# Keys, values and the first MLP norm computed inside Mamba's token loop; first attention scores between the last down blocks

**Trace summary.** How to read it: one execution, slowest core, us unless ns; L and a number is a source line. 1 busy time by engine, 2 the same in 40 slices (tenths; PEclk the granted TensorE clock), 3 DMA queues, 4 the chain that set the end, 5 groups by cost and what they waited for, 6 DMA issues and landing times.

```text
span 1110.9 us, 18531 instructions
## 1 busy us (share of the span) xinstructions
PE 968.1 (87%) x5676; PEld 759.9 (68%) x5677; DVE 526.5 (47%) x1253; ACT 438.0 (39%) x908; POOL 332.4 (30%) x272
## 2 busy tenths in 40 slices
PE   0889898899859998798978789989999999999995
PEld 0445464554626666576767678879889889899994
DVE  7777777886553332766767674412112112112111
ACT  0443526253212222456454445334334334343342
POOL 1151532515101111544655553512122121221221
PEclk9999999998979999799999999999999999999998
DMA  9999900000000000000111602754552554444221
GB/s 330 306 280 285 259 2 1 1 0 1 1 0 1 0 0 1 1 1 19 41 39 41 206 26 74 231 158 94 168 139 43 160 145 112 122 114 115 39 39 24
DMA packets 82736, 100.48 MB, mean 90 GB/s; under 512 B 7040, under 2 KB 76160, under 8 KB 82688
## 3 DMA queue, kind: packets, MB, share of 16 engines
q1 hardware_dynamic: 72464, 86.04, 26.5%
q0 software_dynamic: 10224, 13.83, 7.0%
HBM read 53.92 MB, written 45.94 MB: 90 GB/s over the span
## 4 chain that ended last, share of the span: by engine, by line
PE 52%; DVE 17%; DMA 12%; issue 8%; POOL 5%; ACT 4%; DVEq 0%; POOLq 0%; SPq 0%; ACTq 0%
PE ps L1775 12%; PE ps L1764 10%; DMA out_x<-scr 9%; PE ps L1623 5%; PE ps L1631 5%; DVE reg L491 4%; PE ps L1728 2%; PE ps L1575 2%; PE ps L1560 2%; DMA scr<-slots 2%; DVE scr L814 2%; PE ps L1718 2%; PE ps L1707 1%; POOL slots L1394 1%; PE ps L1551 1%
## 5 line engine op out<-in xcount | busy, mean ns | idle before, releaser
L1285 ACT ACTIVATE reg<-ps,bup 128x128 f32<-128x128 f32 x440 | 161.2, 367 | 250.9 <-PE ps L1764 221.3
L1775 PE MATMUL ps<-r,reg 128*128 128x256 f32 x880 | 210.4, 382 | 1.8 <-DVE scr L863 1.6
L1764 PEld LDWEIGHTS ps<-scr,r 128*128 128x128 f32 x1760 | 205.4, 192 | 6.1 <-issue 3.3
L1764 PE MATMUL ps<-scr,r 128*128 128x128 f32 x1760 | 206.7, 275 | 1.7 <-issue 1.6
L1431 POOL DMA_INDIRECT out_x<-scr x55 | 86.3, 1568 | 326.0 <-DVE scr L863 223.1
L1775 PEld LDWEIGHTS ps<-r,reg 128*128 128x128 f32 x880 | 159.4, 191 | 20.4 <-DVE scr L863 3.1
L843 DVE COPY scr<-ps 128x256 f32<-128x256 f32 x56 | 23.8, 425 | 197.9 <-PE ps L1754 197.9
L1385 POOL TENSOR_TENSOR scr<-scr,smx 128x616 f32<-128x616 f32 x64 | 78.2, 1222 | 96.5 <-DVE smx L819 91.2
L1728 PE MATMUL ps<-reg,scr 128*128 128x128 f32 x640 | 83.9, 280 | 1.1 <-DVE scr L827 1.1
L1728 PEld LDWEIGHTS ps<-reg,scr 128*128 128x128 f32 x640 | 79.7, 197 | 4.0 <-issue 2.3
L860 DVE TENSOR_TENSOR scr<-ps,bdn 128x256 f32<-128x256 f32 x55 | 23.4, 425 | 114.9 <-POOLq L1436 73.1
(11 more groups left out here) (257 smaller groups left out, 1390.5 us busy)
## 6 DMA issues: line engine op xcount, KB each, us to landing
slots<-scr SPq DMA_DIRECT2D x12, 2421.0 KB, 26.2
r<-in_Wup SPq DMA_DIRECT2D x16, 1024.0 KB, 5.8
r<-in_Wdown SPq DMA_DIRECT2D x16, 1024.0 KB, 8.5
scr<-slots SPq DMA_DIRECT2D x56, 134.5 KB, 2.1
X<-in_x SPq DMA_DIRECT2D x4, 512.0 KB, 6.0
out_x<-X SPq DMA_DIRECT2D x4, 512.0 KB, 3.2
bdn<-in_bdown SPq DMA_DIRECT2D x16, 128.0 KB, 8.1
ctxR<-in_ctxR SPq DMA_DIRECT2D x1, 1280.0 KB, 9.3
```

Of the source, the lines that this page charges most:

```text
L1285: A(eT[:, m, :], bank(2 + m % 4, TW), ACT.Gelu, bias=bup[s][:, m:m + 1]).then_inc(S["d_gel"], 1)
L1764: ins = mm(bank(2 + m % 4, TW), wup[s][:, c, m * P:(m + 1) * P], xT[:, c, :], start=(c == 0), stop=(c == KB - 1))
L1775: ins = mm(ps[:, 6 + r, 0:D], eT[:, m, r * P:(r + 1) * P], wdn[s][:, m, :], start=(m == 0), stop=(m == HB - 1))
```

**Timings so far.**

| what | value |
|---|---|
| time, median of 3 (lowest, highest) | 1112.42 us (1111.64, 1115.47) |
| the profiled execution: time / span | 1112.79 us / 1110.9 us |
| busy over the span | PE 968.1 us (87%), DVE 526.5 (47%), ACT 438.0 (39%), POOL 332.4 (30%) |
| PE busy, 295 to 320 us | 13.88 us of 25.00, granted clock 0.82 |
| PE busy, 320 to 443 us | 120.23 us of 123.00, granted clock 0.97 |
| PE busy, 443 to 600 us | 131.21 us of 157.00, granted clock 0.95 |
| PE busy, 600 to 1110 us | 468.64 us of 510.00, granted clock 0.99 |
| MLP down, PE L1631 | 57.9 us for 16 tiles |
| a step's scores on DVE: add the mask L814, row maximum L819 | 795 ns each, 64 times each |

**Computes.**

```python
x = x + _L0_attn_ref(_layernorm(x))          # Mamba2 block, then an MLP, each with its own norm inside
x = x + _L0_xattn_ref(_layernorm(x), ctx_1024, ctx_1024, ...)   # 16 heads over 154 context rows, masks
x = x + _L0_ffn_ref(_layernorm(x), ...)      # 12 experts, top 3
...
# _L0_attn_ref
x = x + _mamba2(_layernorm(x, ln1_w, ln1_b), ...)
x = x + gelu(_layernorm(x, ln2_w, ln2_b) @ fc_w.T + fc_b) @ proj_w.T + proj_b
...
# _L0_xattn_ref; keys and values come from ctx_1024 alone and depend on no token of x
k = ctx_1024 @ Wk.T + bk
v = ctx_1024 @ Wv.T + bv
out = softmax(mask(q @ k.T / 4)) @ v @ Wo.T + bo
```

**Change tried.** Keys move to the head of Mamba's group 1 and go to PSUM banks 0 and 6; ACT, instead of DVE, keeps them with bias and head mask in one step. The folded bias `bo` goes there too. The values of batch 0 and 1 move to the heads of groups 2 and 3 and are copied by ACT over `ctxR`; POOL spreads them into `vone` after Mamba. In Mamba's last group DVE takes the row statistics of MLP group 0, ACT makes the norm, PE turns it and DVE keeps it ahead of the root mean square of Mamba's output. ACT takes the MLP's standard deviation as Ln and Exp instead of Sqrt and DVE's reciprocal. Attention's statistics are taken in two halves of 8 tiles instead of 12 and 4. Its first norm, transposes, query and scores stand between the last down tiles.

```diff
 # DVE, last Mamba group (in the tile loop, where other groups call row_norm)
+                        elif j == 0:
+                            for jj in range(TG):
+                                c(dve.bn_stats(st[:, jj, :], HR[:, jj, :]))
+                        elif j == 1:
+                            f()
+                            moments(0, TG).then_inc(S["b_var"], 1)
+                        else:
+                            dve.wait_ge(S["b_std"], 1 + 1)
...
+                            STT(hnb[:, :], mean[:, 0:TG], -1.0, rstd[:, 0:TG], ALU.mult, ALU.mult).then_inc(S["b_nb"], 1)
                     main(j)
                 if g + 1 < NG:
                     row_turned(g + 1)
+                else:
+                    mlp_turned(0)
...
 # DVE, last MLP group and attention's start
+            att_shifted(0, slice(0, NT // 2))
+            dve.wait_ge(S["b_nT_ps"], KB * NG + 1)
+            for j in range(TG):
+                att_norm(0, j)
+            block_stats(NG - 2)
+            mlp_residual(NG - 1, 0)
+            mlp_residual(NG - 1, 1)
+            att_scores(0, 0)
+            att_scores(0, 1)
+            mlp_residual(NG - 1, 2)
+            att_scores(0, 2)
+            att_scores(0, 3)
+            mlp_residual(NG - 1, 3)
             block_stats(NG - 1)
             f()
-            moments(NT - TG, TG).then_inc(S["c_var"], 1)
...
+            moments(NT // 2, NT // 2).then_inc(S["c_var"], 1)
...
 # ACT, head of a Mamba group, ahead of and behind the copy of xs
+                    if j == 0 and g == 1:
+                        keys_kept()
+                    if j == 0 and g > 1:
+                        values_kept(g - 2, 0)
+                        values_kept(g - 2, 1)
                     act.wait_ge(S["xT_ps"], i + 1 + 1)
                     A(xs[s], bank(4), ACT.Copy).then_inc(S["xs_ready"], 1)
+                    if j == 0 and g > 1:
+                        values_kept(g - 2, 2)
...
+                def keys_kept():
+                    act.wait_ge(S["kb_ready"], 1 + 1)
+                    for k in range(KB):
+                        act.wait_ge(S["k_ps"], k + 1 + 1)
+                        for h in range(2):
+                            ins = A(kbd[:, k, :, h * S2:(h + 1) * S2], ps[:, 6 * k, 0:B * S2].rearrange("p (b n) -> p b n", b=B),
+                                    ACT.Identity, bias=kb2[:, k, h:h + 1], scale=headmask[:, h:h + 1])
+                        ins.then_inc(S["kv_ev"], 1)
...
 # POOL, after Mamba
+            pool.wait_ge(S["kv_ev"], KB + 3 * B + 1)
+            pool.memset(vone[:, :, :, :, :, DK + 1:], 0.0)
+            for b in range(B):
+                values_spread(b)
...
 # PE, head of a Mamba group, behind c_ps
+                if g == 1:
+                    pe.wait_ge(att_in, 9 * 16)
+                    for m in range(KB):
+                        for k in range(KB):
+                            ins = mm(ps[:, 6 * m, 0:B * S2], wk[:, k, m * P:(m + 1) * P], ctxT[:, k, :], start=(k == 0), stop=(k == KB - 1))
+                        ins.then_inc(S["k_ps"], 1)
+                if g > 0:
+                    pe.wait_ge(S["op_ready"], TG * g + 1)
...
+                if g > 1:
+                    for kc in range(KC):
+                        for k in range(KB):
+                            ins = mm(ps[:, (0, 6, 1)[kc // 2], kc % 2 * D:(kc % 2 + 1) * D], ctxR[:, k, g - 2, kc, :], wv[:, k, :],
+                                     start=(k == 0), stop=(k == KB - 1))
+                        if kc % 2 == 1 or kc == KC - 1:
+                            ins.then_inc(S["v_ps"], 1)
...
 # PE, end of the last Mamba group
                 if g + 1 < NG:
                     row_turn(g + 1)
+                else:
+                    pe.wait_ge(S["b_n"], 1 + 1)
+                    pe.wait_ge(S["e_ready"], NT + 1)
+                    for k in range(KB):
+                        for j in range(TG):
+                            ins = pe.transpose(ps[:, 2 + k, j * P:(j + 1) * P], nrm[:, j, k * P:(k + 1) * P], ident)
+                        ins.then_inc(S["b_nT_ps"], 1)
                 out_turn(TG - 1)
...
 # PE, between Mamba and the MLP: the products for keys, values and bo are gone, and with them
-            pe.wait_ge(S["k_flat"], KB + 1)
-            turn_group("b_n", "b_nT_ps", 0)
-
-            pe.wait_ge(S["v_flat"], KC * B + 1 + 1)
...
 # PE, last down tiles
-            for j in range(TG):
-                mlp_down(NG - 1, j)
-                if 1 <= j < 1 + KB:
-                    att_turn(0, j - 1)
+            for k in range(KB):
+                att_turn(0, k)
+            mlp_down(NG - 1, 0)
             att_query(0)
+            mlp_down(NG - 1, 1)
             pe.wait_ge(S["kv_ready"], 1 + 1)
-            for u in (0, 2):
-                att_scores_pair(0, u)
+            att_scores_pair(0, 0)
+            mlp_down(NG - 1, 2)
+            att_scores_pair(0, 2)
+            mlp_down(NG - 1, 3)
             att_group(0, 1, None)
```

More of the change, by code:

```diff
@@ L115, in build @@
         rstd = sb("rstd", [P, NT])
+        kb2 = sb("kb2", [P, KB, 2])
+        hnb = sb("hnb", [P, TG])
         la = sb("la", [P, NT])
@@ L175, in build @@
         rsum = sb("rsum", [P, AH])
-        kTs = [cut(B * S2) for _ in range(KB)]
         gnb = cut(TG)
@@ L225, in build @@
         ytok = cut(SUB).bitcast(U32)
-        assert at[0] >= SPAN
+        at[0] = max(at[0], SPAN)
         padrow = cut(RW)
@@ L466, in row_turned, with mlp_turned @@
                     TS(nT[:, k, :], bank(2 + k), col("ln1w", k), col("ln1b", k), ALU.mult, ALU.add).then_inc(S["nT_ready"], 1)
+            def mlp_turned(g):
+                for k in range(KB):
+                    dve.wait_ge(S["b_nT_ps"], KB * g + k + 1 + 1)
+                    TS(nT[:, k, :], bank(2 + k if g == 0 else k), col("ln2w", k), col("ln2b", k), ALU.mult, ALU.add).then_inc(S["b_nT"], 1)
             def dt_raw(g):
@@ L577, in _ @@
                 dve.wait_ge(S["z_act"], TG * g + TG + 1)
+                if g == 1:
+                    rbo = rowv[:, RO["bo"]:RO["bo"] + D]
+                    dve.wait_ge(S["bo_ps"], 1 + 1)
+                    TT(rbo, rbo, ps[:, 1, 0:D], ALU.add).then_inc(S["bo_ready"], 1)
                 before(0)
@@ L589, in _ @@
                     row_turned(g + 1)
+                else:
+                    mlp_turned(0)
+                if g == 0:
+                    TT(kb2[:, :, :], colv[:, CO["bk"]:CO["bk"] + KB].unsqueeze(2).to_broadcast([P, KB, 2]),
+                       headmask[:, 0:2].unsqueeze(1).to_broadcast([P, KB, 2]), ALU.mult).then_inc(S["kb_ready"], 1)
                 dve.wait_ge(S["ss_ready"], TG * g + TG + 1)
@@ L627, in mlp_norm @@
                     c(ins) if j < TG - 1 else ins.then_inc(S["b_n"], 1)
[L629 to L632, removed]
             def mlp_residual(g, j):
@@ L648, in block_stats, with mlp_group @@
                     c(dve.bn_stats(st[:, ds(i, 1), :].squeeze(1), X[:, ds(i, 1), :].squeeze(1)))
[L650 to L655, removed]
-                    f()
-                    moments(0, NT - TG).then_inc(S["c_var"], 1)
+            def mlp_group(g):
+                mlp_stats(g + 1)
+                if g > 0:
+                    block_stats(g - 1)
+                if g == NG - 2:
+                    f()
+                    moments(0, NT // 2).then_inc(S["c_var"], 1)
+                mlp_norm(g + 1)
@@ L658, in mlp_group @@
                 for j in range(TG):
                     mlp_residual(g, j)
[L660 to L670, removed]
+                    if j == 1:
+                        mlp_turned(g + 1)
@@ L671, in mlp_group, with att_shifted @@
                 restart()
+            def att_shifted(n, half):
+                dve.wait_ge(S["c_std"], n + 1 + 1)
+                dve.sem_inc(dve_pad, 1)
+                STT(anb[:, half], mean[:, half], -1.0, rstd[:, half], ALU.mult, ALU.mult).then_inc(S["a_nb"], 1)
             dve.wait_ge(S["h_done"], NT + 1)
-            mlp_norm(0)
             dve.wait_ge(att_in, 9 * 16)
-            for k in range(KB):
-                dve.wait_ge(S["k_ps"], k + 1 + 1)
-                TS(kTs[k], ps[:, k, 0:B * S2], col("bk", k), None, ALU.add).then_inc(S["k_flat"], 1)
@@ L679, in _ @@
-            mlp_turned(0)
             for i in range(len(sc)):
                 c(dve.memset(sc[i], 0.0))
[L682 to L690, removed]
@@ L691, in _ @@
-            c(TS(qbias[:, :], colv[:, CO["bq"]:CO["bq"] + KB], 1.0 / DK ** 0.5, None, ALU.mult))
[L692 to L700, removed]
+            c(TS(qbias[:, :], colv[:, CO["bq"]:CO["bq"] + KB], 1.0 / DK ** 0.5, None, ALU.mult))
@@ L703, in _ @@
             restart()
[L704 to L707, removed]
+            for g in range(NG - 1):
+                mlp_group(g)
             c(dve.tensor_copy(run, rowv[:, RO["tstart"]:RO["tstart"] + E]))
@@ L922, in att_group @@
                         att_scores(following, u - 12)
+                    if g == 0 and u == 3:
```

(100 more changed lines are left out.)

29 lines of the change are left out of this document (9 added, 20 removed).

**Effect.** Run time went down by 2.9%.

The changed kernel takes 1080.92 us (median of four runs, 1079.49 to 1083.22) against 1113.76 us for the kernel before (four runs, the three of the table above and one more): a ratio of 0.9712 with a 95% interval of 0.9687 to 0.9736. The profiled execution spans 1079.9 us, 31.0 us less than the one before.

The account below looks back on a forecast made before the run. PE was taken to set the pace (87% busy), with both gains reaching the end because what follows is PE-bound. The sum was 1112.4 - 24 + 2.5 - 8.5 = 1082.4, say 1082 us, range 1076 to 1090.

Parts of the forecast that it names:

- two holes in PE's work: PE's 24.9 us between Mamba and the MLP, and 32 us at attention's start holding about 23 us of work.
- The sign: Whole kernel: faster by over 0.3% at chance 0.96, within 0.3% at 0.02, slower at 0.02.
- The hole between Mamba and the MLP: Mamba's last projection to first block up: 24.9 us hole closes, blocks up follow at once; gain about 24 us.
- The heads of Mamba's groups: Moved keys (3.3 us) and values (4.4 us a batch) fall into 3.2 us of PE waits; 2.5 us charged.
- The norm in the last group: Mamba's last group: DVE's statistics and kept transposes ahead of the root mean square delay its end about 1 us.
- Attention's start: Last block up to first turned weights: scores between down tiles start weights some 10 us earlier; gain 8.5 us.
- the forecast's 1.5 us: Behind attention's first weights: last residual and statistics of eight tiles, ahead of later scores, take back about 1.5 us.

**Why the prediction was right, and where it was not.**

The prediction was 1082 us (1076 to 1090) and faster, by closing two holes in PE's work. The kernel took 1080.92 us. The sign and, in the main, the mechanism are right. A gain of 3.0 us from PE's clock was left out and the cost at the group heads was 3.5 us too small; the two nearly cancelled, so that the number came out this close is in part luck.

**Main cause.** PE sets the pace, and it stood idle or short of work between Mamba and the MLP and at attention's start. The 24.9 us between Mamba's last projection and the first block up are gone (-25.1 us), and from there to attention's first turned weights the time fell from 134.45 to 121.84 us (-12.6 us). PE's idle time over the span fell from 142.8 to 116.5 us with the same number of products. With the first MLP norm alone put back behind Mamba the kernel took 1094.51 us, clear of the changed kernel's 1080.92 and 1083.17. With query and first scores alone put back behind the down tiles it took 1087.81 us; there the intervals overlap, and the 5.0 us that the stage grew in the trace carry the reading. Keys and values were not put back alone, and neither were ACT's Ln and Exp or the halves of the statistics.

**The hole between Mamba and the MLP, forecast 24 us of gain.** It was 25.1 us. The prediction had PE wait in the hole for the norm as well as for DVE to keep the values. In the trace PE never waited for the norm there: DVE had it done at 299.1 us, and PE was at the values and the bias until 306.8. The wait of 11.12 us ahead of the blocks up lasted until DVE had kept the values and the bias; the turned norm was kept about 1.1 us into it. So the norm was hidden under the work that was to be moved, and closing the hole needs both parts. With keys and values moved and the norm late, a hole of 9.35 us stays and the blocks up start at the low clock, 12.3 us in all by the traces. The move of keys and values alone took 24.9 - 9.35 = 15.5 us out of the hole and put 8.9 us into Mamba's groups (3.3, 2.8 and 2.8 us), net about 6.7 us.

**The clock behind the hole, not forecast.** The kernel before came out of 11.1 us of idle with its first blocks up at up to 1217 ns a product, the later ones at 592. The granted clock was 0.84 of full from Mamba's end to the first block up and 0.94 from there to attention's weights; in the changed kernel it is 1.00 there. With the old hole filled by products that nobody reads the stage took 3.0 us less, though the whole time did not move by more than its noise (1111.14 against 1112.69 us). That is part of the 12.6 us. The trace agrees with the Trainium skill on the two levels. In "TensorE: Matmul & The Clock Gate", section "What's actually happening", it says that the throttled state is the default and activity lifts it, 1.2 against 2.4 GHz; the 1217 against 592 ns here are such a step.

**The heads of Mamba's groups, forecast 2.5 us of cost for three.** This term was too small: the three groups grew by 6.0 us in the first profile (1.7, 1.4, 3.0) and by 8.6 us in a second profile of the same kernel (67.37, 67.55 and 50.11 us against 64.61, 64.60 and 47.19). The prediction reasoned with work: 3.2 us of waits at the head against 3.3 to 4.6 us of products. As work it nearly fits. Counted from the group's first small products (the decay of the state), PE turns the first tile's output after 20.43 us in group 3, before and after, and after 20.50 in place of 19.67 us in group 2. What the prediction left out is the clock. Before, in group 3, PE's low stretch lay in the head itself, where the score products took 3.78 us against 1.98 at full clock. With the head full these are fast, PE reaches the wait for DVE behind the first tile earlier and waits 2.5 in place of 1.3 us, and the low stretch now falls on the state and output products behind it. In group 3 these take 7.3 us in place of 4.2, about the 3.0 us by which the group grew, and in group 2 they take 5.8 in place of 4.2. This is read from the traces. No run made a group shorter: with the wait filled in groups 2 and 3 the products behind it were fast again (4.2 us), but others became slow, and group 3 took 54.7 us. That added work of PE and ACT is part of the cost is thus not excluded. In group 1 PE waits 1.52 us for the copy of xs, which stands behind the keys' copies on ACT, and the next score products take 3.56 us; no run tested that.

**The norm in the last group, forecast 1 us of cost.** It cost nothing that can be seen: the last group took 50.14 us with it, 49.98 without it, 50.02 without its moments (the seven small DVE instructions for mean and variance) alone. The moments are slow (below), but they lie under PE's slow products.

**Attention's start, forecast 8.5 us of gain, 10 at the first turned weights less 1.5 right behind.** Of the 12.6 us, 3.0 are the clock, so 9.6 are this step. With the first MLP norm behind Mamba, where the blocks up start at the low clock as they did before, the same stage took 124.65 us, 9.8 less than before. The order of the scores is 5.0 us of it by the traces. The rest was not isolated by a run; in the kernel before PE waited 2.77 us for the norm between its last down tiles, and the tile behind that wait took 4.80 us in place of 3.62, and both are gone. The rest of attention took 1.5 us more (218.71 against 217.25 us), which leaves 8.1. That this matches the forecast's 1.5 us is luck as far as the runs show: with the same code for attention this part took 216.5 us with the norm behind Mamba and 215.6 with the wait in Mamba filled.

**The sum.** Forecast: -24 + 2.5 - 8.5 = -30.0. Traced: -25.1 - 3.0 - 8.1, +6.0 for Mamba's groups, +0.8 ahead of them, -1.6 in the experts: -31.0. The last two are no larger than what the same code shows from profile to profile (118.3 and 116.8 us ahead of the groups, 438.8 and 441.4 in the experts, in the two profiles of the changed kernel). The missing 3.0 us of clock and the missing 3.5 us of heads stood on opposite sides.

**What to carry to other kernels.**

Ask of a hole two things: which work can fill it, and what the engine's clock is when it comes out; here 12 us of hole and clock came back with the first norm alone, since it had been hidden under the very products that were moved away. When independent work is moved into short waits on a serial chain, do not price only the overflow: the low clock that used to lie in those waits can show up behind the next wait, and that may be on the chain. Judge such a move by the stage's length, not by whether the work fits, and expect a few us to come and go in later stages whose code did not change.

**What the runs showed of the hardware that was not expected.**

A low stretch of PE's clock moved with the waits. Filling one wait of 2.5 us brought the three products behind it from 7.42 to 4.19 us, and products behind other waits of 2.01 and 3.04 us became slow in their turn. Filling the old hole gave 3.0 us in the MLP, and the attention behind it lost 2.7 us at a granted clock of 0.95 against 0.97. Why a stage with unchanged code gets a lower clock was not settled, and the mean clock does not by itself tell its length: with the wait filled in Mamba, attention took 215.6 us at 0.95 as well.

Small DVE instructions on SBUF were held up beside POOL. The timeline of the changed kernel in Mamba's last group, DVE's moments (mean and variance of group 0's rows, instructions of 128x4 elements) and POOL's large elementwise products:

```profile
272.63 1.90 POOL L1379 TENSOR_TENSOR scr<-consts,s_a 128x1024 f32<-128x1024 f32 x1
272.69 1.86 DVE L412 TENSOR_TENSOR lc<-st 128x4 f32<-128x4 f32 x1
...
274.59 2.20 DVE L414 TENSOR_SCALAR mean<-la 128x4 f32<-128x4 f32 x1
...
275.50 1.26 POOL L1393 TENSOR_TENSOR scr<-scr,rowv 128x512 f32<-128x512 f32 x1
...
276.70 0.15 DVE L415 SCALAR_TENSOR_TENSOR var<-lb 128x4 f32<-128x4 f32 x1
```

L412 ends with POOL's L1379 (274.55 and 274.53 us), L414 with POOL's L1393 (276.79 and 276.76); with POOL out of the way such an instruction takes 0.15 to 0.17 us. The seven moments took 5.3 us. The Trainium skill says in "SBUF — State Buffer", section "SBUF: two separate sides", that DVE and GpSimd share a pair of ports as an exclusive lock, held for the whole instruction by a GpSimd instruction, or by a DVE instruction in a two-port mode or with two SBUF inputs while GpSimd reads SBUF; the ends that coincide here agree with it. In this kernel it cost nothing that can be seen while PE was slow at that place (the last group took 50.02 us without the moments and 50.14 with them); with PE's wait filled, the same moments held ACT's square and PE waited 3.04 us. Both steps together, the wait filled and the moments elsewhere, were not tried.
